# Transposes moved from TensorE to DMA, down products one block late, three row buffers, in an attention and expert kernel on eight cores

**Trace summary.** One profiled execution on the slowest core, in us unless ns is written; L12 is line 12 of the kernel. 1 busy time (PEld: TensorE's weight loads), 2 busy tenths in 40 slices (PEclk: granted clock), 3 DMA queues, 4 the chain that ended last, 5 costly groups with the idle time before them and its releaser, 6 DMA issues.

```text
span 2383.2 us, 41979 instructions; the slowest of 8 cores (2300.1 to 2383.3 us)
## 1 busy us (share of the span) xinstructions
PE 2212.2 (93%) x16242; PEld 1519.6 (64%) x16242; DVE 621.7 (26%) x1440; ACT 557.0 (23%) x1366; POOL 665.6 (28%) x629
## 2 busy tenths in 40 slices
PE   4989899899999899899989997999899899899997
PEld 2444444444777577577667775777667677577775
DVE  5444445675121112112112111112112111121211
ACT  6433442322121121121112121112112112111211
POOL 0000000001333343343334343344334334334431
PEclk9999999999999999999999999999999999999999
DMA  8323339123426925932692288229719728822312
GB/s 270 97 88 108 103 92 187 54 71 87 92 37 103 171 46 87 168 60 41 110 167 37 35 141 143 36 38 159 124 28 155 130 36 140 144 37 33 42 27 36
DMA packets 104079, 223.95 MB, mean 94 GB/s; under 512 B 59984, under 2 KB 60240, under 8 KB 91600
## 3 DMA queue, kind: packets, MB, share of 16 engines
q0 software_dynamic: 85008, 162.25, 42.0%
q1 hardware_dynamic: 18880, 59.03, 7.5%
HBM read 1035.80 MB, written 66.06 MB: 462 GB/s over the span
## 4 chain that ended last, share of the span: by engine, by line
PE 68%; DMA 22%; DVE 5%; issue 3%; ACT 1%; POOL 0%; DVEq 0%; SPq 0%; POOLq 0%; ACTq 0%
PE PS L966 36%; PE PS L986 16%; DMA wgu_sb<-wgu,igu 12%; PE PS L944 8%; DMA out<-y_sb,sidx 6%; PE PS L849 5%; DMA wd_sb<-wd,idn 2%; DMA out<-xr 2%; PE PS L868 1%; DVE orr L638 1%; PE PS L910 1%; DVE lstat L405 1%; DVE st L375 1%; PE PS L932 1%; DVE attn_t L463 0%
## 5 line engine op out<-in xcount | busy, mean ns | idle before, releaser
L966 PE MATMUL PS<-xt,wgu_sb 128*128 128x256 bf16 x9984 | 1111.1, 273 | 23.5 <-DMA wgu_sb<-wgu,igu 14.3
L966 PEld LDWEIGHTS PS<-xt,wgu_sb 128*128 128x128 bf16 x9984 | 974.8, 98 | 154.0 <-issue 32.2
L715 DVE TENSOR_TENSOR h_sb<-sg_sb,PS 128x256 bf16<-128x256 f32 x624 | 260.2, 421 | 1446.2 <-ACT sg_sb L818 1242.7
L986 PE MATMUL PS<-wd_sb,h_sb 128*128 128x512 bf16 x2496 | 556.5, 383 | 57.3 <-DMA wd_sb<-wd,idn 57.3
L986 PEld LDWEIGHTS PS<-wd_sb,h_sb 128*128 128x128 bf16 x2496 | 242.8, 98 | 354.8 <-issue 79.2
L349 POOL DMA_INDIRECT wgu_sb<-wgu,igu x304 | 304.2, 1001 | 555.4 <-PE PS L966 534.6
L818 ACT ACTIVATE sg_sb<-PS 128x256 f32<-128x256 f32 x624 | 237.8, 385 | 823.5 <-PE PS L966 786.0
L358 POOL DMA_INDIRECT wd_sb<-wd,idn x152 | 150.2, 988 | 461.6 <-PE PS L986 461.6
L824 ACT ACTIVATE y_sb<-PS,wrow 128x512 f32<-128x512 f32 x156 | 94.5, 688 | 610.9 <-PE PS L986 467.5
L944 PE MATMUL PS<-xn_tm,attn_t 128*128 128x512 bf16 x1024 | 232.6, 386 | 1.4 <-DVE attn_t L463 1.4
L849 PE MATMUL PS<-xn_fm,xw 128*128 128x512 bf16 x1024 | 231.2, 384 | 1.2 <-ACT xn_fm L745 1.2
(11 more groups left out here) (126 smaller groups left out, 543.0 us busy)
## 6 DMA issues: line engine op xcount, KB each, us to landing
xr<-x SPq DMA_DIRECT2D x32, 512.0 KB, 3.8
out<-xr SPq DMA_DIRECT2D x32, 512.0 KB, 2.8
x_sb<-x SPq DMA_DIRECT2D x8, 1024.0 KB, 17.5
x_sb<-x SPq DMA_DIRECT2D x16, 512.0 KB, 5.8
xnd<-xn_tm SPq DMA_DIRECT2D x32, 256.0 KB, 4.4
wgu_sb<-wgu POOLq DMA_DIRECT2D x8, 1024.0 KB, 34.8
wgu_sb<-wgu,igu POOLq DMA_INDIRECT x304
wd_sb<-wd POOLq DMA_DIRECT2D x4, 1024.0 KB
```

Source lines behind the costliest of these rows:

```text
L715: v.tensor_tensor(h_sb[:, fc * BLK:(fc + 1) * BLK], sg_sb[k % 3][:], GB[k % 3][:, BLK:2 * BLK], op=ALU.mult).then_inc(v_h, 1)
L966: i = t.matmul(GB[k % 3][:, which * BLK:(which + 1) * BLK], wgu[:, o + dc * 128:o + (dc + 1) * 128], xt[j % 2][:, dc * BLK:(dc + 1) * BLK] ...
L986: i = t.matmul(DB[2 * i2 + half][:], h_sb[:, fc * BLK + i2 * 128:fc * BLK + (i2 + 1) * 128], wd[:, fc * D + half * 512:fc * D + (half + 1) ...
```

**Starting point.**

| | before |
|---|---|
| median of 3 runs | 2406.6 us (2377.34 to 2524.63) |
| profiled execution: its time | 2385.68 us |
| its span, slowest core (core 3) | 2383.2 us |
| spans of cores 0 to 3 | 2356.3, 2383.3, 2378.0, 2383.2 us |
| spans of cores 4 to 7 | 2315.7, 2318.1, 2305.1, 2300.1 us |
| granted TensorE clock, cores 0 to 7 | 0.982 to 0.990 |
| TensorE busy | 2212.2 us (93%) |
| VectorE, ScalarE, GpSimd busy | 26%, 23%, 28% |
| weights, gathers, accumulating transfers (software queue) | 162.25 MB, 42.0% of the DMA engines' time |
| other transfers (hardware queue) | 59.03 MB, 7.5% |

**Task.**

```python
def _layernorm(x, axis=-1, eps=1e-5):
    m = jnp.mean(x, axis=axis, keepdims=True)
    v = jnp.var(x, axis=axis, keepdims=True)
    return (x - m) / jnp.sqrt(v + eps)
# x: (16, 2048, 1024) f32; w_lhs, w_rhs: (1, 1, 1024); 8 experts, D 1024, F 2048
def attn(x, w_lhs, w_rhs):
    scores = jnp.einsum('nsd,ntd->nst', x * w_lhs, x * w_rhs)
    return jnp.einsum('nst,ntd->nsd', jax.nn.softmax(scores, axis=2), x)
def ffn(x, router, gating, up, down):
    probs = jax.nn.softmax(jnp.einsum('BSD,DE->BSE', x, router), axis=-1)
    weights, indices = jax.lax.top_k(probs, 2)
    norm = jax.nn.softmax(weights, axis=-1)
    full = jnp.sum(jax.nn.one_hot(indices, 8) * norm[..., None], axis=2)
    fuse = jax.nn.silu(jnp.einsum('BSD,EDF->BSEF', x, gating)) * jnp.einsum('BSD,EDF->BSEF', x, up)
    return jnp.einsum('BSED,BSE->BSD', jnp.einsum('BSEF,EFD->BSED', fuse, down), full)
xn = _layernorm(x)
out = x + attn(xn, w_lhs, w_rhs) + ffn(xn, router, gating, up, down)
```

**Change tried.** The 128 x 128 transposes leave TensorE, and their copies VectorE: the probabilities, the second sequence's normalized rows and the gathered rows are transposed by DMA, issued from SyncE, SBUF to SBUF. The probabilities have two transposed buffers, the gathered rows three buffers before and after the transpose. TensorE runs the down products of block `j - 1` behind the gate and up products of block `j`, with two `h_sb`; those of the last block go half by half. A block's two accumulating transfers are both issued behind the gate and up products two blocks later, with no transfer of that kind left between weight chunks. The routing work sits earlier in the attention loop and behind the other work of its step on VectorE, ScalarE and TensorE. The numbers of matmuls other than transposes, and the bytes of weights, stay.

```diff
-        h_sb = place("h_sb", NFC * BLK, BF16, b0)
-        y_sb = [place(f"y_sb{i}", 2 * D, F32, b0 + 8192 + 8192 * i) for i in range(2)]
-        sg_sb = [place(f"sg_sb{i}", BLK, F32, b0 + 24576 + 1024 * i) for i in range(3)]
+        h_sb = [place(f"h_sb{i}", NFC * BLK, BF16, b0 + 8192 * i) for i in range(2)]
+        y_sb = [place(f"y_sb{i}", 2 * D, F32, b0 + 16384 + 8192 * i) for i in range(2)]
+        sg_sb = [place(f"sg_sb{i}", BLK, F32, b0 + 32768 + 1024 * i) for i in range(3)]
+        xg2 = place("xg2", 2 * D, BF16, b0 + 36864)
+        xt2 = place("xt2", NDC * BLK, BF16, b0 + 40960)
...
-        xg = [place(f"xg{i}", 2 * D, BF16) for i in range(2)]
-        xt = [place(f"xt{i}", NDC * BLK, BF16) for i in range(2)]
+        xg = [place(f"xg{i}", 2 * D, BF16) for i in range(2)] + [xg2]
+        xt = [place(f"xt{i}", NDC * BLK, BF16) for i in range(2)] + [xt2]
 
         attn = place("attn", S, BF16)
-        attn_t = place("attn_t", S, BF16)
+        attn_t = [place(f"attn_t{i}", S, BF16) for i in range(2)]
...
-        Q_LOG = (3, 7, 11, 15)
-        Q_CUM = 19
-        Q_OH = 22
-        Q_IDX = 30
+        Q_LOG = (3, 5, 7, 9)
+        Q_RA = 10
+        Q_CUM = 13
+        Q_OH = 16
+        Q_IDX = 25
...
-            return a_fm, NP0 + n - LNT + 1
+            p = (n - LNT) // 2
+            return d_fm[p % 2], 32 * (p // 2 + 1)
 
         def ln_pair(q):
-            return q < 2 * NP0 and q % 2 == 0
+            return q < NP0
...
+                if s == 1:
+                    p = tc // 2
+                    if p >= 2 and tc % 2 == 0:
+                        sp.wait_ge(d_fm[p % 2], 32 * (p // 2))
+                    sp.dma_start_transpose(out=fm3(1)[:, :, tc * 128:(tc + 1) * 128],
+                                           in_=xn_tm1[:, tc * D:(tc + 1) * D]).then_inc(d_fm[p % 2], 16)
...
+            def probs_t(q):
+
+                sp.wait_ge(a_exp, q + 1)
+                if q >= 2:
+                    sp.wait_ge(t_av, q - 1)
+                sp.dma_start_transpose(out=attn_t[q % 2][:].rearrange("p (kc t) -> p kc t", kc=LNT),
+                                       in_=attn[:]).then_inc(d_at[q % 2], 16)
...
+                probs_t(q)
...
+                    if ln_pair(q - 1):
+                        ln_tile(LNT + 2 * (q - 1))
+                        ln_tile(LNT + 2 * (q - 1) + 1)
+
+            def rows_t(j):
+
+                sp.wait_ge(d_xg[j % 3], 32 * (j // 3 + 1))
+                if j >= 3:
+                    sp.wait_ge(t_gu, (j - 2) * NFC)
+                xt3 = xt[j % 3][:].rearrange("p (dc t) -> p dc t", dc=NDC)
+                for i in range(2):
+                    sp.dma_start_transpose(out=xt3[:, :, i * 128:(i + 1) * 128],
+                                           in_=xg[j % 3][:, i * D:(i + 1) * D]).then_inc(d_xt[j % 3], 16)
+
+            rows_t(0)
+            rows_t(1)
...
+            for j in range(2, NB):
+                rows_t(j)
...
                 pool.dma_start(out=wgu[:, g * 4096:(g + 1) * 4096], in_=wgu_h[g * 128:(g + 1) * 128, :]).then_inc(d_gu0, 16)
...
+                pool.wait_ge(a_y, 4 * j + 2 * (i + 1))
                 if i == 0:
...
-                    pool.wait_ge(a_y, 4 * (j + 1))
...
+            pool.wait_ge(t_av, NQ)
+            gather(2)
+
             for j in range(NB):
-                if j + 2 < NB:
-                    pool.wait_ge(t_xt, 2 * (j + 1))
-                    gather(j + 2)
-                if j > 0:
-                    add_rows(j - 1, 0)
-                    if j + 1 == NB:
-                        add_rows(j - 1, 1)
+                if j + 3 < NB:
+                    pool.wait_ge(d_xt[j % 3], 32 * (j // 3 + 1))
+                    gather(j + 3)
...
-                        if j > 0 and g == 4:
-                            add_rows(j - 1, 1)
+                if j >= 2:
+
+                    pool.wait_ge(t_gu, (j + 1) * NFC)
+                    add_rows(j - 2, 0)
+                    add_rows(j - 2, 1)
+                if j > 0:
                     for g in range(NGD):
-                        pool.wait_ge(t_d, j * NFC + 4 * g + 4)
-                        c = (j + 1) * NGD + g
+                        pool.wait_ge(t_d, (j - 1) * NFC + 4 * g + 4)
+                        c = j * NGD + g
                         pool.indirect_dma_start(
                             out=wd[:, g * 4096:(g + 1) * 4096], out_offset=None, in_=wd_h[:, :],
                             in_offset=bass.IndirectOffsetOnAxis(ap=idn[:, c:c + 1], axis=0),
                             bounds_check=last_d, oob_is_err=False).then_inc(d_wd[g], 16)
-            for i in range(2):
-                add_rows(NB - 1, i)
+            for j in (NB - 2, NB - 1):
+                for i in range(2):
+                    add_rows(j, i)
...
-            def copy_attn_t(q):
-                for half in range(2):
-                    v.wait_ge(t_at, 2 * q + half + 1)
-                    if half == 0 and q > 0:
-                        v.wait_ge(t_av, q)
-                    v.tensor_copy(attn_t[:, half * 1024:(half + 1) * 1024], TB[half]).then_inc(v_at, 1)
...
-            def rows_t(j, i):
-                v.wait_ge(t_xt, 2 * j + i + 1)
-                v.tensor_copy(xt[j % 2][:].rearrange("p (dc t) -> p dc t", dc=NDC)[:, :, i * 128:(i + 1) * 128],
-                              TB[0].rearrange("p (dc t) -> p dc t", dc=NDC)).then_inc(v_xt, 1)
-
-            rows_t(0, 0)
-            rows_t(0, 1)
...
+                    if fc == 0 and j >= 2:
+                        v.wait_ge(t_d, (j - 1) * NFC)
+                    v.tensor_tensor(h_sb[j % 2][:, fc * BLK:(fc + 1) * BLK], sg_sb[k % 3][:], GB[k % 3][:, BLK:2 * BLK],
...
-                    s.wait_ge(t_at, 2 * q)
+                    s.wait_ge(d_at[(q - 1) % 2], 16 * ((q - 1) // 2 + 1))
...
+            def results(j, i):
+
+                if j == NB - 1:
+                    s.wait_ge(t_last, i + 1)
+                else:
+                    s.wait_ge(t_d, (j + 1) * NFC)
+                if j >= 2:
+                    s.wait_ge(d_y, 32 * (j - 1))
+                for half in range(2):
+                    s.activation(y_sb[j % 2][:, i * D + half * 512:i * D + (half + 1) * 512], DB[2 * i + half][:],
+                                 AF.Copy, scale=wrow[:, 2 * j + i:2 * j + i + 1]).then_inc(a_y, 1)
 
             for j in range(NB):
                 for fc in range(NFC):
...
                     if k >= 3:
                         s.wait_ge(v_h, k - 2)
                     s.activation(sg_sb[k % 3][:], GB[k % 3][:, 0:BLK], AF.Silu).then_inc(a_si, 1)
-                s.wait_ge(t_d, (j + 1) * NFC)
-                if j >= 2:
-                    s.wait_ge(d_y, 32 * (j - 1))
-                for i in range(2):
-                    for half in range(2):
-                        s.activation(y_sb[j % 2][:, i * D + half * 512:i * D + (half + 1) * 512], DB[2 * i + half][:],
-                                     AF.Copy, scale=wrow[:, 2 * j + i:2 * j + i + 1]).then_inc(a_y, 1)
+                if j > 0:
+                    results(j - 1, 0)
+                    results(j - 1, 1)
+            results(NB - 1, 0)
+            results(NB - 1, 1)
...
-                t.wait_ge(a_exp, q + 1)
-
-                if q > 0:
-                    t.wait_ge(v_at, 2 * q)
-                elif q == 0:
-                    t.wait_ge(v_fm, NP0)
-                    t.wait_ge(a_fm, NP0)
-                if q > 0 and ln_pair(q - 1):
-                    t.wait_ge(a_fm, NP0 + q + 1)
-                if q - 1 in Q_LOG:
-                    t.wait_ge(a_lg, Q_LOG.index(q - 1) + 2)
-                if q == Q_CUM + 1:
-                    t.wait_ge(v_cum, 1)
-                if Q_OH < q <= Q_OH + 8:
-                    t.wait_ge(v_acc, q - Q_OH)
-                for half in range(2):
-                    for k in range(8):
-                        kc = half * 8 + k
-                        i = t.transpose(TB[half][:, k * 128:(k + 1) * 128], attn[:, kc * 128:(kc + 1) * 128], ident)
-                    i.then_inc(t_at, 1)
                 if q + 1 < NQ:
...
                 sq = q // LNT
+                t.wait_ge(d_at[q % 2], 16 * (q // 2 + 1))
                 for kc in range(16):
-                    if kc % 8 == 0:
-                        t.wait_ge(v_at, 2 * q + kc // 8 + 1)
                     for dh in range(2):
-                        i = t.matmul(AB[dh][:], attn_t[:, kc * 128:(kc + 1) * 128],
+                        i = t.matmul(AB[dh][:], attn_t[q % 2][:, kc * 128:(kc + 1) * 128],
                                      xn_tm[sq][:, kc * D + dh * 512:kc * D + (dh + 1) * 512],
                                      start=(kc == 0), stop=(kc == 15))
                 i.then_inc(t_av, 1)
 
-            rows_t(0, 0)
-            rows_t(0, 1)
-            for j in range(NB):
+            def gate_up(j):
                 for fc in range(NFC):
                     k = j * NFC + fc
                     g = fc // 2
                     if fc == 0:
```

(141 more changed lines are left out.)

16 lines of the change are left out of this document (1 added, 15 removed).

**Outcome.** Faster: a run takes 8.3% less time than it did.

The kernel after takes 2171.6 us (median of 10 runs, 2170.2 to 2301.6), that before 2394.7 us in the same series; the ratio is 0.917, 95% interval 0.914 to 0.920.

| core | 0 | 1 | 2 | 3 | 4 | 5 | 6 | 7 |
|---|---|---|---|---|---|---|---|---|
| span before, us | 2356.3 | 2383.3 | 2378.0 | 2383.2 | 2315.7 | 2318.1 | 2305.1 | 2300.1 |
| span after, us | 2163.6 | 2167.4 | 2159.4 | 2167.7 | 2159.9 | 2163.8 | 2168.8 | 2163.9 |

A forecast was written before the change was run, and what follows sets the result against it. TensorE, busy 93% of the span, was taken to bound the kernel nearly everywhere the change acts. 2386 - 70 (transposes) - 45 (weight waits) - 2 (end) + 20 (misses, DMA traffic) = 2289 us, with 2250 to 2355 us for 8 in 10.

The forecast's parts named there:

- The term for the weights: Expert changes: with down products late and no accumulating transfer among weight chunks, some 45 of 57 us of waits come back.
- a gate phase more: Expert changes: down weights, freed after gate weights have mostly landed, get one more gate phase to arrive; part of the 45 us.
- The accumulating transfers among the weight chunks: Expert changes: a 30 us transfer holds GpSimd, next weights come 45 us later; removal is part of the 45 us.
- The transposes taken off TensorE: Attention and expert blocks: transposes lie between matmuls, so removing them takes 28 + 7 + 35, 70 us, off the path.
- The 28 us for the probabilities: Attention: 16 transposes of a query tile's probabilities are 0.89 us; 32 x 0.89 = 28 us saved.
- the 7 us for the second sequence's rows: Attention: eight transposes of a row tile are 0.45 us; 16 x 0.45 = 7 us saved.
- The price of the DMA transposes: Attention and expert changes: 20 us added for transposes missing their slot and for added DMA traffic.
- fits behind the scores, narrowly: Attention: 512 KB of probabilities may need 5 to 9 us by DMA, against about 10 us free.
- The way to a slower kernel: Attention: probability transposes over 13 us set the step, 4 us more per tile, weights delayed alike, about 2430 us; slower 0.08.
- The end: Kernel end: halving the last block's down products gives perhaps 2 us.

**Why the prediction was wrong.**

The direction was right; the predicted 2289 us was 117 us too slow, and the measured 2171.6 us lies outside its range of 2250 to 2355 us.

**Main cause.** The largest single part of the gain comes from running the down products one block late, which takes the waits for down weights out of the changes of expert. With the down products put back in place and everything else of the change kept, the kernel took 2255.7 us instead of 2171.6, 84 us more, with 63.9 us of waits for down weights on the slowest core, against 3.3 us. The reason is the load in front of these weights, and not a longer time for them. At one change of expert GpSimd asked for the first chunk of down weights 35.9 us before it was needed with the products late, and 36.0 us before with the products in place. With them late the DMA engines had finished the gate weights and stood empty (share 0.00 at 702 to 704 us) before the down weights were asked for at 708.7 us; with them in place the down weights were asked for at 678.9 us, behind gate weights still on their way, and the DMA engines were full from 650 to 750 us.

That price is core 3's. On cores 4 to 7 the same edit made the span only 16 to 46 us longer. Core 6 lost 15.1 us to down weights; its DMA engines moved 207 GB/s from 660 to 700 us of that run, core 3's 169 GB/s, both full. Why the rates differ was not tried.

**The term for the weights: the right part of the kernel, about half the size.** The prediction put 45 us on it, from the 57.3 us of waits for down weights in the page, and gave the down weights a gate phase more to arrive; that phase was not there, as the 35.9 and 36.0 us show. What it also said, that they are freed when the gate weights have mostly landed, is what the trace shows. The expert stage of core 3 shortened by 129.4 us. Of these, 76 x 0.45 = 34.2 us are the transposes of rows (those of the first block come before the stage), 75.4 us are idleness of TensorE (79.8 us before, 4.4 us after), and the other 19.8 us are products that took less time (mean granted clock 0.99 before, 1.00 after). The prediction left out the 14.3 us of waits for gate weights and the 8.1 us for the product of SiLU and up, which stand in the same list as the 57.3 us, and it left out the slow products, which no list of waits has. It also expected to get only part of the 57.3 us back; all but 3.3 us went.

**The accumulating transfers among the weight chunks: a smaller part than the prediction made of them.** It read the chain of waits (30 us of an accumulating transfer, then 45 us of weights) as the mechanism beside the late products. With those transfers put back among the weights, and the down products late, the kernel took 2193 to 2210 us, 22 to 38 us more, and the waits for down weights stayed away. With both put back it took 2270.2 us, 99 us more. A chain says what ended last, not what would have ended last without it. At the place that the prediction read, GpSimd waited 4.12 us for the transfer of 30 us:

```profile
785.93 1.61 POOL L326 DMA_INDIRECT out<-y_sb,sidx  x1 [4.12 <-DMA out<-y_sb,sidx]
```

And with no accumulating transfer among the weights, but the down products in place, each down chunk of a new expert still waited.

**The transposes taken off TensorE: right.** 0.90 us a block was predicted from the rows. With the gathered rows transposed by TensorE again a block took 42.65 us against 41.76, and the kernel 2210.3 us, 39 us more than after, where 35 were in the sum. The 28 us for the probabilities and the 7 us for the second sequence's rows were not taken apart by a run of their own.

**The attention: the step that was missing.** The sum had 28 + 7 us of transposes there and put the waits at nothing; the stage shortened by 83.5 us on core 3. Before, VectorE took a pair's statistics and ScalarE normalized it ahead of the next query tile's maximum and exponentials, and TensorE stood some 2.7 + 0.5 us a pair behind them. That waiting was 23.6 us in the list of waits of the kernel before, on a line that the prediction did not use. The transpose by DMA alone brought the start of the expert stage from 603.8 to 592.8 us and only moved the wait to the exponentials, and made no difference to the total (ratio 1.0035, 0.999 to 1.008); with the pair's statistics and normalization also put behind the softmax it began at 575.7 us, 17.1 us earlier again (one trace, core 3). From there to 520.3 us the change has 32 x 0.89 = 28.5 us of transposes of probabilities, 10.9 us of waits for late normalized rows (it does a pair in each of eight tiles), one wait of 7.4 us for exponentials in the part where the routing runs, 8 x 0.57 = 4.6 us for the one-hot products and 4.4 us of waits for copies at the end. That list, 55.8 us less a new wait of 4.8 us, gives 51.0 of the 55.4 us; it is read from rows and was not taken apart by runs, and neither was the earlier place of the routing.

**The price of the DMA transposes: 20 us were put on it, almost none came.** The prediction held that the transpose of a tile's probabilities fits behind the scores, narrowly. 512 KB of probabilities took 4.2 to 7.8 us from issue to landing; the median of 5.7 us is inside the 5 to 9 us of the prediction, and TensorE waited 5.3 us for them in all, nearly all before the last tile, which has no next scores to hide behind. The Trainium skill (Advanced Engine Details and Errata, X-Bar Transpose (TRN2)) says that a transposing DMA on this chip is as fast as a plain one. The trace agrees within a quarter: a plain load of 512 KB from HBM had a median of 4.6 us beside the 5.7 us. One transpose of gathered rows sat 33.6 us in SyncE's queue, and no product waited for it; whether two row buffers would have covered that too is not shown, as no run went back to two. The way to a slower kernel that the prediction named, transposes of over 13 us, did not come; its 2430 us does not follow from its terms either, as 32 x 4 = 128 us on 2289 are 2417 us, and the same again 2545 us.

**The end:** 2 us were predicted, 2.6 us came.

In short: 49 us were missing in the expert stage (129.4 against 35 + 45), 48 us in the attention (83.5 against 35), and the 20 us of allowance, set against these gains, were not needed; together these are the 117 us.

**What to carry to other kernels.**

Where weights stream into buffers that TensorE frees, count for each chunk the time from freed to needed, and also what is in the DMA queue before it: here the first was 36 us with and without the gain, and the second made it. Moving the down products behind another block's gate and up products was worth 84 us, the removal of the transposes of the gathered rows 39 us. Go through every line of the list of waits before the sum is closed, also those in stages where the change looks like a mere rearrangement. Taking a waiting instruction out of an in-order engine does not end the wait while the work behind it stays in the same order on the other engines: the next instruction meets it.

**What the runs showed of the hardware.**

A wait costs more than its idleness. In the run with the down products in place, TensorE stood idle 5.65 us and then took 6.18 us for 16 matmuls that take 3.61 us otherwise. The windows of that run, core 3 (the value behind the last bracket is the granted clock):

```profile
720.50:726.80 6.30, 6.18 (x16) 2.10 (x16) 0.00 (x0) 0.00 (x0) 0.00 (x0) 0.58 1.04 160
742.40:770.00 27.60, 27.60 (x255) 24.74 (x254) 6.23 (x15) 7.96 (x19) 9.92 (x10) 1.00 0.39 62
```

A mean granted clock of 0.58 means that most of these 6 us ran at the lower of its two levels, 1.2 GHz; the gate and up products later ran at 1.00. The Trainium skill (TensorE: Matmul & The Clock Gate, Part 1: The HAM clock gate) says that the array falls back to 1.2 GHz when it is idle and returns to 2.4 GHz with work; the trace agrees. In the attention before, idleness of 2.7 us was followed by slow products at some pairs and not at others: the next 32 products with the rows took 8.76 us or 7.07 us.

One thing stays open. On cores 0 and 1 before, nearly every block lost some 2 us in its first gate and up products (44.6 us from block to block, 42.65 us on cores 4 to 7), with pauses of ScalarE that no wait of the program explains. The timeline of ScalarE before, core 0:

```profile
694.68 0.40 ACT L818 ACTIVATE sg_sb<-PS 128x256 f32<-128x256 f32 x1
698.17 0.38 ACT L818 ACTIVATE sg_sb<-PS 128x256 f32<-128x256 f32 x1 [3.09 <-PE PS L966]
701.64 0.66 ACT L818 ACTIVATE sg_sb<-PS 128x256 f32<-128x256 f32 x2 [3.08 <-remote]
```

The first gather and accumulating transfer of the block are issued in that stretch. After the change, with both accumulating transfers begun at the down products and the gathers still in the gate phase, the blocks have no such loss on any core (41.8 us each); with the transfers back in the gate phase, waits for `h_sb` came back on core 3 (11.0 us), and on cores 4 to 7 nearly all blocks stayed at 41.8 us. That ties the loss to the accumulating transfers, not to a mechanism: why ScalarE pauses was not tried.
